# State copies and sums of y one step or more later in a selective scan, weight casts on ScalarE

### What is the reference?

```python
xn = _layernorm(x)                                   # 4 sequences, 4096 tokens, 1024 wide
x = x + attn(xn) + ffn(xn)
# attn (a selective scan), 2048 channels e, 16 states n
x = _rmsnorm(resid, norm_w)
skip = x @ skip_w.T
x = silu(conv(x @ in_w.T))
A = -jnp.exp(A_log)
delta = jax.nn.softplus(x @ wd1.T @ wd2.T + wd2_b)
Bm, Cm = x @ wb.T, x @ wc.T
# for every token t:
A_bar = jnp.exp(dt[..., None] * A)
h = A_bar * h + (dt * xt)[..., None] * bt[:, None, :]
y = jnp.einsum('ben,bn->be', h, ct)
# then
y = ((y + x * W_D) * silu(skip)) @ out_w.T
# ffn: quantised to FP4 in blocks of 16, 2816 wide
h = silu(fp4_linear(x, w_gate)) * fp4_linear(x, w_up)
return fp4_linear(h, w_down)
```

### Which lines change?

In the own scan the copy of a last state moves from two scans behind to four, ahead of the exponential of the same round; the sum of y moves from three scans behind to four, with a new rule at the start of a step. In the feed-forward the bf16 weights are made on ScalarE, in eighths of a block, after each of the four silu, and no longer on VectorE.

```diff
@@ ffn
+        eighths_of = lambda u, si: range((4 * u + si) * 8 * NW // (4 * NU), (4 * u + si + 1) * 8 * NW // (4 * NU))
...
-                    pool.wait_ge(g_w.sem, i + 1)
+                    pool.wait_ge(g_w.sem, 8 * (i + 1))
...
+                def weight(act, u, si):
+                    for e in eighths_of(u, si):
+                        i, a = e // 8, e % 8
+                        if a == 0:
+                            if i >= 2:
+                                act.wait_ge(g_st[i % 2].sem, 16 * (i // 2))
+                            act.wait_ge(g_ld[i % 2].sem, 16 * (i // 2 + 1))
+                        sc = 1.0 if casts[i][1] is sow else normw_sb[:, a:a + 1]
+                        act.activation(out=wb[i % 2][:, a, :], in_=wl[i % 2][:, a, :], func=AF.Copy,
+                                       scale=sc).then_inc(g_w.up())
                 for u in range(NU + 2):
                     if u < NU:
                         silu(act, u, 0)
+                        weight(act, u, 0)
                     if 1 <= u <= NU:
                         magnitude(act, u - 1, 0)
                         magnitude(act, u - 1, 1)
                     if u < NU:
                         silu(act, u, 1)
+                        weight(act, u, 1)
                     if u >= 2:
                         evict(act, u - 2, 0)
                         evict(act, u - 2, 1)
                     if u < NU:
                         silu(act, u, 2)
+                        weight(act, u, 2)
                         silu(act, u, 3)
+                        weight(act, u, 3)
...
-                def weight(v, i):
-                    src, dst, et = casts[i]
-                    if i >= 2:
-                        v.wait_ge(g_st[i % 2].sem, 16 * (i // 2))
-                    v.wait_ge(g_ld[i % 2].sem, 16 * (i // 2 + 1))
-                    if dst is sow:
-                        v.tensor_copy(wb[i % 2][:], wl[i % 2][:]).then_inc(g_w.up())
-                    else:
-                        v.tensor_tensor(wb[i % 2][:], wl[i % 2][:],
-                                        normw_sb[:].unsqueeze(-1).broadcast_to((128, 8, 128)),
-                                        ALU.mult).then_inc(g_w.up())
...
-                    if u < NU:
-                        for i in casts_of(u):
-                            weight(v, i)
@@ scan_own, TensorE
-                for k in range(U * NS + 3):
+                for k in range(U * NS + 4):
...
-                    upto = k - 3
-                    if w > 0 and n in (3, 4):
-                        upto = w * NS - 1
+                    upto = k - 4
+                    if w > 0 and n == 4 and k < U * NS:
+                        upto -= 1
@@ scan_own, ScalarE
                     if k >= 4:
                         act.wait_ge(s_h.sem, k - 3)
+                    if 4 <= k < (NCK - 1) * ET * NS + 4:
+                        p = k - 4
+                        pc, pw = p % (ET * NS), width(p // NS)
+                        act.activation(out=h0_sb[:, pc:pc + 1], in_=hb[p % 4][:, pw - 1:pw],
+                                       func=AF.Copy).then_inc(s_c.up())
                     act.activation(out=ab[k % 4][:, 0:width(w)], in_=dtile[w % 2][:, 0:width(w)], func=AF.Exp,
                                    scale=A_sb[:, col:col + 1])._wait_ge(s_ex.sem, 3 * (w + 1)).then_inc(s_a.up())
-
-                    if 2 <= k < (NCK - 1) * ET * NS + 2:
-                        p = k - 2
-                        pc, pw = p % (ET * NS), width(p // NS)
-                        act.activation(out=h0_sb[:, pc:pc + 1], in_=hb[p % 4][:, pw - 1:pw],
-                                       func=AF.Copy)._wait_ge(s_h.sem, p + 1).then_inc(s_c.up())
```

More of the change, by code:

```diff
@@ L523, in ffn @@
         casts_of = lambda u: range(u * NW // NU, (u + 1) * NW // NU)
+        eighths_of = lambda u, si: range((4 * u + si) * 8 * NW // (4 * NU), (4 * u + si + 1) * 8 * NW // (4 * NU))
         g_ld = [Sem(nc, f"f_ld_w{j}") for j in range(2)]
-        g_w = Sem(nc, "f_dve_w")
+        g_w = Sem(nc, "f_act_w")
         g_st = [Sem(nc, f"f_st_w{j}") for j in range(2)]
```

### What does the profiler show before the change?

The page is one execution under the profiler, slowest core; times in us unless marked ns, Lnnn a source line. Parts: engine busy times, 40 slices in busy tenths (PEclk is TensorE's granted clock), DMA queues, the critical chain, the costliest instruction groups (busy, mean ns, idle before and its releaser), DMA issues. The chain is left out here.

```text
span 3437.6 us, 56547 instructions; the slowest of 8 cores (3341.7 to 3437.6 us)
## 1 busy us (share of the span) xinstructions
PE 2218.3 (65%) x20468; PEld 1319.7 (38%) x20468; DVE 2840.2 (83%) x2436; ACT 1887.3 (55%) x2633; POOL 2088.7 (61%) x1288
## 2 busy tenths in 40 slices
PE   1222289999999678366566554666666657777676
PEld 0122255555555344233333332333333334444442
DVE  6888867777777598788888889888888899999992
ACT  6777722222222366466666665666666656666660
POOL 6899911110110000488888886888888879899881
PEclk9999999999999899677877886888888878788788
DMA  6556532323222422320010002111111211211113
GB/s 204 186 185 194 164 99 86 105 85 100 96 92 90 158 112 100 111 72 23 23 35 23 23 23 84 51 57 48 48 48 48 92 43 48 71 48 48 53 43 132
DMA packets 141366, 287.94 MB, mean 84 GB/s; under 512 B 55584, under 2 KB 62112, under 8 KB 141024
## 3 DMA queue, kind: packets, MB, share of 16 engines
q1 hardware_dynamic: 122576, 213.29, 19.1%
q0 software_dynamic: 18512, 70.96, 6.0%
HBM read 194.38 MB, written 89.83 MB: 83 GB/s over the span
## 5 line engine op out<-in xcount | busy, mean ns | idle before, releaser
L1547 DVE TENSOR_TENSOR_SCAN s_hb<-s_ab,h_sb,s_psu 128x896 f32<-128x896 f32 x768 | 1554.3, 2065 | 191.6 <-PE s_psu L1346 130.9
L1588 POOL TENSOR_TENSOR s_hcb<-s_hb,s_Crep 128x896 bf16<-128x896 f32 x768 | 1436.9, 1893 | 282.9 <-DVE s_hb L1547 247.0
L1489 ACT ACTIVATE s_ab<-s_dt,A_sb 128x896 f32<-128x896 f32 x768 | 787.7, 1032 | 160.2 <-DVE s_hb L1547 155.9
L1346 PE MATMUL s_psu<-s_Bd,s_dxT 128*128 128x64 bf16 x10752 | 520.7, 207 | 373.1 <-DVE s_hb L1547 322.7
L1346 PEld LDWEIGHTS s_psu<-s_Bd,s_dxT 128*128 128x128 bf16 x10752 | 465.2, 107 | 592.7 <-issue 549.4
L1356 PE MATMUL s_psy<-s_hcb,eye_sb 128*128 128x512 bf16 (+1 forms) x1536 | 494.7, 423 | 193.9 <-POOL s_hcb L1588 191.4
L1495 ACT ACTIVATE h_sb<-s_hb 128x1 f32<-128x1 f32 x512 | 102.5, 200 | 473.3 <-DVE s_hb L1547 467.5
L634 ACT ACTIVATE f_h<-f_psg 128x384 f32<-128x384 f32 (+1 forms) x168 | 77.1, 459 | 452.4 <-PE f_psu L591 452.4
L588 PE MATMUL f_psg<-wgT,f_xq 128*128 128x384 bf16 (+1 forms) x1344 | 229.2, 314 | 49.0 <-DVE f_hx L669 45.2
L392 PE MATMUL w_psc<-eye_sb,w_q 128*128 128x128 bf16 x696 | 89.1, 307 | 258.9 <-POOL w_q L330 253.6
L591 PE MATMUL f_psu<-wuT,f_xq 128*128 128x384 bf16 (+1 forms) x1344 | 230.2, 315 | 0.0
(11 more groups left out here) (115 smaller groups left out, 3225.7 us busy)
## 6 DMA issues: line engine op xcount, KB each, us to landing
w_xl<-x_own SPq DMA_DIRECT2D x42, 512.0 KB, 4.6
s_xct<-sxc SPq DMA_DIRECT2D x48, 448.0 KB, 4.2
s_ymt<-sym SPq DMA_DIRECT2D x28, 512.0 KB, 5.4
sxc<-c3o_xc POOLq DMA_DIRECT2D x16, 768.0 KB, 3.5
s_skw<-sskw SPq DMA_DIRECT2D x48, 256.0 KB, 4.2
w_x<-wg SPq DMA_DIRECT2D x22, 512.0 KB, 3.8
w_x<-wu SPq DMA_DIRECT2D x22, 512.0 KB, 4.7
racc<-w_r SPq DMA_DIRECT2D x21, 512.0 KB, 5.5
```

What stands on the lines that cost most here:

```text
L1346: mi = pe.matmul(ps_u[k % 2][:, tb * 64:(tb + 1) * 64], dxT[w % 2][:, tb, :], Bd[:, tb, n, :], start=True, stop=True)
L1489: act.activation(out=ab[k % 4][:, 0:width(w)], in_=dtile[w % 2][:, 0:width(w)], func=AF.Exp, scale=A_sb[:, col:col + 1])._wait_ge(s_ex.sem ...
L1547: v.tensor_tensor_scan(hb[k % 4][:, 0:width(w)], ab[k % 4][:, 0:width(w)], ps_u[k % 2][:, 0:width(w)], h0_sb[:, col:col + 1], ALU.mult, AL ...
L1588: pool.tensor_tensor(hcb[k % 4][:, 0:wd], hb[k % 4][:, 0:wd], Crep[:, n, 0:wd], ALU.mult)._wait_ge(s_h.sem, k + 1).then_inc(s_hc.up())
```

### How long did it take before?

| what | value |
|---|---|
| time, median of 3 | 3441.0 us |
| profiled execution, its own time | 3439.22 us |
| its span (core 4) | 3437.6 us |
| spans of even cores | 3432.6 to 3437.6 us |
| spans of odd cores | 3341.7 to 3353.3 us |
| granted TensorE clock, mean, core 4 / core 5 | 0.876 / 0.811 |
| busy, core 4: PE / DVE / ACT / POOL | 2218.3 / 2840.2 / 1887.3 / 2088.7 us |
| feed-forward, core 4 | about 440 to 1180 us of the span |
| own scan and last output, core 4 | about 1400 us to the end |

### What did the forecast say?

The prediction took VectorE to set the pace in the scan and TensorE in the feed-forward. Its terms summed as 3,441 - 115 (scan) - 25 (feed-forward) = 3,300 us, range 3,240 to 3,375.

### Faster or slower?

The changed kernel takes 3231.1 us (median), where the kernel before took 3441.0.

The account below looks back on a forecast made before the run.

Parts of the forecast that it names:

- VectorE sets the pace of the scan: Scan stage: VectorE scans for 1,493.7 of the 1,900 us shown and stands idle before scans for 182.6 us.
- The 115 us for the scan: Scan stage: about 115 us of the 182.6 us that VectorE stands idle before scans should go.
- Copies worth the 54.5 us that scans wait for ScalarE: Scan stage: waits for exponentials (46.1 us) and copied states (8.4 us) should nearly go with copies four behind.
- large hole: Scan, once per 41 us step: GpSimd's late s_hcb blocks TensorE's queue for 2.79 us; the scan waits 2.74 us.
- the second hole: Scan, in a step of channels: a hole of 1.31 us that follows late evictions on ScalarE.
- Two thirds of the 125.3 us for `s_psu` go: Scan stage: about two thirds of the waits for TensorE's s_psu go; the rest returns as waits for free s_hb.
- GpSimd's lag: Scan: strongest way to the other side; it returns in full through s_hb and, with feed-forward weight loads, gives 3,430 us.
- Feed-forward, 25 us: Feed-forward: TensorE's idle before gate matmuls falls from 45.2 to about 15 us; net gain 25 us.
- the estimate of 2.7: Feed-forward on ScalarE: 384 weight pieces at about 0.3 us each, so 2.7 us per 17.6 us half-tile.
- Odd cores follow: Whole kernel: the other cores, at about 3,345 us, have the same waits and should drop too.

### Why was the prediction right in direction and short in size?

**Main cause.** The kernel got 6.1% faster mostly because the copies of the last states no longer stop ScalarE's queue. With only the copies moved from two scans behind to four, the kernel took 3328.5 us instead of 3441.5 (ratio 0.9664): 116 us by the ratio, over half of the whole gain of 210. With only the sums of y moved from three behind to four it took 3363.5 us (77 us less), and the feed-forward stage of the changed kernel is 39 us shorter.

**VectorE sets the pace of the scan, and its idle time is the gain: right.** Idle time before scans fell from 191.6 to 28.1 us, 163.5 of the 176 us by which the stage shrank.

**The 115 us for the scan: its own terms make nearly 138.** The forecast let nearly all of the 54.5 us go that scans wait for ScalarE, and two thirds, 83.5, of the 125.3 us that they wait for `s_psu`; it wrote 115 and does not say where the other 23 went. Measured over the whole stage, the waits that ScalarE ends fell by 57, those for `s_psu` by 107, and the scans' busy time, for which the forecast had no term, by 16.

**Copies worth the 54.5 us that scans wait for ScalarE: the main error.** As a row it came out, 57 us. As the worth of the copies it was half: alone they gave 116 us. The figure counts only the waits that ScalarE ends itself. A copy takes 0.20 us, but it stood in ScalarE's program behind the exponential and waited for a scan only two back, and everything behind it waited too: delta, then GpSimd's product (53.7 us of waiting in the scan stage, 48.7 of it for delta; 0.0 afterwards), then `s_hcb`, then the sum of y, then `s_psu`. The profile puts such a hole down to the last link, TensorE. With the copies alone moved, waits of scans for `s_psu` fell from 130.9 to 85.6 us though TensorE's program was the same. The window of the trace before from which the forecast took its large hole has the start of the chain, 6 us ahead of the sum that came late at 2239.30 (start and us, engine, line, idle before and its releaser):

```profile
2233.58 0.20 ACT L1495 ACTIVATE h_sb<-s_hb 128x1 f32<-128x1 f32 x1 [0.83 <-DVE s_hb L1547]
...
2234.20 0.95 ACT L1431 ACTIVATE s_dt<-s_dt 128x896 f32<-128x896 f32 x1
...
2235.23 2.09 POOL L1564 TENSOR_TENSOR s_dxt<-s_dt,s_xct 128x896 f32<-128x896 f32 x1 [1.67 <-ACT s_dt L1431]
```

The forecast stopped at the product as the cause of GpSimd's delay; the product itself was waiting for delta, and delta stood behind a copy. The trace before showed the worth of the copies without any run: the last of the three chunks of tokens makes no copies and stood idle for 26.8 us, the first two for 87.6 and 77.3. The prediction did see that late evictions on ScalarE made the second hole, and that copies four behind would let ScalarE run ahead, but gave neither a price of its own. So the direction was no luck, as both parts help, but the forecast put the larger share on the smaller part. The Trainium skill's page "PSUM — Partial Sum Buffer", section "Engine vs sequencer instructions", says that the queues of ScalarE, VectorE and GpSimd are strict FIFO; the runs agree, with 116 us for moving one short copy per scan.

**Two thirds of the 125.3 us for `s_psu` go, the rest returns as waits for a free `s_hb`: wrong in the second half.** Of the 130.9 us over the whole stage 23.6 are left, and waits for GpSimd's `s_hcb` stayed at 0.3 us. That return does exist: with the sums alone moved, scans wait 14.6 us for `s_hcb`, while the product still waits for delta. With the copies moved too, the product no longer waits for delta in any of the 47 steps after the first, and GpSimd's lag stays within what four buffers hold. The two parts were priced one by one, and the help that one gives the other was left out.

**A term that was missing.** The scans' busy time fell from 1554.3 to 1538.7 us: scans that follow at once overlap a little (below).

**Feed-forward, 25 us: mechanism right, size low.** TensorE's waits for the first product fell from 45.2 to 1.8 us, not to 15. The pieces on ScalarE cost 0.391 us (256 scaled by the norm) and 0.300 us (128 unscaled), 118 us in all or 2.8 per half-tile, near the estimate of 2.7, but raised TensorE's waits for evictions by only 4.5 us on core 4, from the 1.6 us for `f_hqT` in this row of before to 6.1:

```profile
L609 PE MATMUL f_psd<-wdT,f_hqT 128*128 128x512 bf16 x924 | 209.2, 383 | 25.9 <-DVE f_r L688 24.3 <-ACT f_hqT L644 1.6
```

The stage gained 38.7 us where 25 were forecast. That it is the order that counts was shown by leaving the casts on VectorE and placing them ahead of the last product of a half-tile instead of the first: the kernel took 3395.0 us, 46 less, with the scan as before.

**Odd cores follow: right.** Core 5 fell from 3341.7 to 3212.0 us, staying just below the even ones.

### What carries over to other kernels?

A releaser named in the idle time of the pacing engine is only the last link: follow the wait back through the engines until one waits for the pacing engine itself, and look there for an instruction that waits for more recent work than it must (here a copy needed only in the next chunk of tokens). Small copies belong as far behind as the buffers allow, ahead of the work whose wait covers theirs, so that they add no wait of their own to an in-order queue. Where an engine has a hole late in its loop, moving a task into that hole can do as much as giving it to another engine (46 us here, against 39). And a loop that skips the suspect in some of its iterations is an experiment already made.

### What did the hardware show that was not expected?

Scans that follow at once overlap a little: ten in a row took 19.83 us, 1.98 each, where a lone one of the same 128x896 shape takes 2.07 us. The mean of a single one hardly changed (2065 ns before, 2061 after). So of the 15.6 us by which the busy time of 768 scans fell, about 12.5 are overlap in longer rows (768 times the mean, less the busy time: 31.6 us before, 44.1 after) and 3 the shorter mean.

On ScalarE a piece of 128x128 from f32 to bf16 takes 391 ns when it is scaled by a column of the norm's weights and 300 ns when the scale is the constant 1, with the same form otherwise. The Trainium skill's page "ScalarE: Activation LUTs", section "What ACT_TABLE_LOAD costs", says that each [128,1] pointer operand adds about 93 ns to an ACTIVATE; the trace agrees, with 91 ns.

The odd core, which makes the same 48 blocks in half as many half-tiles, pays more for them on ScalarE: TensorE's waits for evictions in its feed-forward rose from 1.6 to 25.6 us on core 5, while its waits for products fell from 68.0 to 1.7.
